# Running the row-maximum pass 9 slots ahead of the exponential pass instead of 8

### Which function is being tuned?

```python
q, k, v = Wq @ ln(x) + bq, Wk @ ctx + bk, Wv @ ctx + bv      # per entry, 16 heads x 8
dot  = einsum('bhdt,bhds->bhts', q, k) / sqrt(8)             # 256 x 256 per head
dot  = mask * dot - (1 - mask) * 1e6
amap = softmax(dot, axis=-1) * mask
x    = x + tanh(g_xattn) * einsum('bhts,bhds->bhdt', amap, v)
x    = x + tanh(g_ffn) * bitlinear(silu(bitlinear(ln(x), W1)), W2)   # FF = 1024
```

### What does the change do?

The lead goes from 8 slots to 9. The loop, and every engine's copy of it, begins at -9. The first nine steps hold max matmuls alone, and the last nine slots exp matmuls alone. Between them, an exp slot and the max slot beside it differ by an odd number, so the four matmuls of one half lie in four different row groups, where before two and two shared a group. The events that are tied to the max pass (late projections of queries and keys, split, shift) come one slot earlier against the exp pass.

```diff
     SLOTS = B * HP
     QUADS = SLOTS // 2
-    AHEAD = 8
+    AHEAD = 9
     QH = H // 4
```

### What does the profiler show before the change?

The page is one execution under the profiler, slowest core; times in us unless marked ns, Lnnn a source line. Parts: engine busy times, 40 slices in busy tenths (PEclk is TensorE's granted clock), DMA queues, the critical chain, the costliest instruction groups (busy, mean ns, idle before and its releaser), DMA issues.

```text
span 302.7 us, 3989 instructions
## 1 busy us (share of the span) xinstructions
PE 232.4 (77%) x1422; PEld 128.0 (42%) x1430; DVE 136.7 (45%) x250; ACT 115.2 (38%) x152; POOL 93.5 (31%) x208
## 2 busy tenths in 40 slices
PE   0446566999996799969978899599969968983323
PEld 0224332555762336436633365366436535423202
DVE  1626451663443524764363446653555662312330
ACT  1410018456423434455234254552445374451011
POOL 3170153700028053413082433230403223303421
PEclk9999999999999999995575656955575595556555
DMA  4589922300000014000000140000000002000000
GB/s 125 171 192 336 333 111 104 109 3 3 2 0 4 0 64 148 1 3 2 0 2 2 41 172 1 3 4 0 3 3 2 2 2 90 19 0 0 19 0 17
DMA packets 12407, 15.87 MB, mean 52 GB/s; under 512 B 1492, under 2 KB 8420, under 8 KB 12388
## 3 DMA queue, kind: packets, MB, share of 16 engines
q1 hardware_dynamic: 8260, 11.35, 11.1%
q10 hardware_dynamic: 4128, 4.26, 4.9%
HBM read 5.91 MB, written 1.05 MB: 23 GB/s over the span
## 4 chain that ended last, share of the span: by engine, by line
PE 61%; DVE 15%; POOL 8%; ACT 5%; DMA 4%; issue 4%; ACTq 1%; POOLq 1%; SPq 0%; DVEq 0%
PE ps_pv L885 12%; PE ps_exp L867 11%; PE ps_max L858 8%; DVE nmx L655 7%; PE ps_max L895 5%; PE ps_exp L768 4%; PE ps_max L943 4%; PE ps_exp L927 3%; DVE hb L709 3%; PE ps_exp L935 3%; DMA wqkv<-in_L_xattn_Wq 2%; PE ps_exp L769 2%; DMA q<-parts 2%; PE ps_exp L753 2%; PE ps_max L903 2%
## 5 line engine op out<-in xcount | busy, mean ns | idle before, releaser
L655 DVE TENSOR_REDUCE nmx<-ps_max 128x2 f32<-128x512 f32 x128 | 82.5, 687 | 73.7 <-PE ps_max L858 71.7
L530 ACT ACTIVATE probs<-ps_exp 128x1024 f32<-128x1024 f32 x64 | 65.5, 1023 | 65.2 <-PE ps_exp L867 65.1
L867 PE MATMUL ps_exp<-q,k 32*128 32x256 f32 x256 | 56.5, 448 | 11.6 <-DVE hb L709 7.5
L885 PE MATMUL ps_pv<-probs,v_aug 128*32 128x256 f32 x512 | 62.1, 576 | 0.0
L858 PE MATMUL ps_max<-k,q 32*128 32x256 f32 x256 | 49.2, 390 | 8.8 <-DMA q<-parts 4.6
L867 PEld LDWEIGHTS ps_exp<-q,k 32*128 32x128 f32 x256 | 35.1, 272 | 35.3 <-issue 16.1
L858 PEld LDWEIGHTS ps_max<-k,q 32*128 32x128 f32 x256 | 37.6, 291 | 10.8 <-DVE nmx L655 5.6
L288 POOL TENSOR_SCALAR rstd<-mv 128x1 f32<-128x1 f32 (+1 forms) x13 | 3.3, 253 | 96.2 <-DVE mv L699 74.8
L885 PEld LDWEIGHTS ps_pv<-probs,v_aug 128*32 128x32 f32 x512 | 12.4, 133 | 13.8 <-issue 11.8
L935 PE MATMUL ps_exp<-ident,hq 128*128 128x128 f16 x64 | 8.2, 309 | 11.6 <-POOL hq L386 11.6
L709 DVE SCALAR_TENSOR_TENSOR hb<-hb,ps_exp 128x1024 f32<-128x1024 f32 x8 | 9.7, 1215 | 14.7 <-ACT hb L569 14.7
(11 more groups left out here) (111 smaller groups left out, 256.8 us busy)
## 6 DMA issues: line engine op xcount, KB each, us to landing
k<-parts SPq DMA_DIRECT2D x9, 256.0 KB, 2.4
q<-parts SPq DMA_DIRECT2D x9, 256.0 KB, 2.9
w_nat<-in_L_ffn_W ACTq DMA_DIRECT2D x2, 1024.0 KB, 11.6
k<-kfix SPq DMA_DIRECT2D x4, 256.0 KB, 7.5
out<-x_sb SPq DMA_DIRECT2D x8, 128.0 KB, 1.8
k<-parts SPq DMA_DIRECT2D x6, 128.0 KB, 5.0
q<-qfix SPq DMA_DIRECT2D x3, 256.0 KB, 9.1
c_sb<-in_ctx ACTq DMA_DIRECT2D x1, 512.0 KB, 13.7
```

The lines of the kernel that those rows point to most:

```text
L530: nc.scalar.activation(probs[:, s % PROBS, :], ps_exp[:, exp_at[("exp", s)] % 2, :], ACT.Exp).then_inc(S["exp_done"], 1)
L655: nc.vector.tensor_reduce(nmx[:, b % 2, :, HP * (u // 2) + 2 * j + u % 2], ps_max[:, at % VEC, :].rearrange("t (c s) -> t c s", c=2), AX_X ...
L867: ins = nc.tensor.matmul(bank[:, o:o + T], at_rows(k4, b, h)[:, c * 128:(c + 1) * 128], at_rows(q4, b, h), start=True, stop=True)
L885: ins = nc.tensor.matmul(ps_pv[32 * j:32 * j + 32, 0:T], v_aug[:, b // 2 % 2, v0:v0 + 32], probs[:, g % PROBS, o:o + T], start=(half == 0 ...
```

### What were the times without the change?

| what | before |
|---|---|
| time, median of 3 runs | 304.83 us (300.92 to 306.83) |
| the profiled execution: its time, its span | 304.6 us, 302.7 us |
| TensorE matmul busy | 232.4 us (77%) |
| VectorE, ScalarE, GpSimd busy | 136.7, 115.2, 93.5 us |
| chain that ended last, by engine | PE 61%, DVE 15%, POOL 8%, ACT 5%, DMA 4%, issue 4% |
| its share by line | attend (L885) 12%, exp scores (L867) 11%, max scores (L858) 8%, row maxima (L655) 7% |

### Faster or slower?

The edit saved 12.1% of the run time.

| what | before | after |
|---|---|---|
| time, median of 4 runs | 303.36 us (300.92 to 306.83) | 273.64 us (264.50 to 282.97) |
| ratio | | 0.879, 95% interval 0.867 to 0.892 |
| the profiled execution: its time, its span | 304.6, 302.7 us | 282.97, 281.1 us |
| TensorE matmul busy | 232.4 us (77%) | 199.4 us (71%) |
| VectorE, ScalarE, GpSimd busy | 136.7, 115.2, 93.5 us | 134.9, 115.1, 93.8 us |

The change takes about 30 us off, where 10.8 us net (12 less 1.2) were forecast. The times after it fall into two groups, 264.5 to 267.3 and 280.0 to 283.0 us; the ratio goes by the quicker group, and the medians alone give 0.90.

What follows compares the result with a forecast made beforehand. The prediction took TensorE to set the pace where the change acts, with VectorE next. From 304.8 us it took 12 us and added 1.2 us for the start, about 294 us, with a range of 285 to 305 us.

Steps and rivals of the forecast that it cites:

- 10.8 us net (12 less 1.2): Whole kernel: 12 us saved in the slots with both passes, less 1.2 us added at the start.
- the clock taken as given: Score part of the slots: about 0.4 us saved a slot at this clock, half of that where the clock is high.
- I take half of it, 12 us: Slots with both passes: of 22 us at most, half is counted, for high clock, waits and weight loads.
- The bound of this step: Slots with both passes: two of three steps of 0.21 us or more go, 0.4 us times 55, 22 us at most.
- part of the slots wait and turn the gain into a longer wait: Slots waiting for VectorE, GpSimd or the feed-forward chain only lengthen their wait; one reason for 12 of 22 us.
- part of the slots run at the high clock: Slots with both passes: where the clock is high the saving is half of 0.4 us; one reason for 12 us.
- weight loads might keep the four groups from overlapping fully: Score matmuls of a slot: weight loads, 272 ns each, may prevent full overlap; one reason for 12 us.
- adds 1.2 us: Start: one more step of max matmuls alone, about 1.7 us, with some 0.4 us given back later.
- The row of the start on which the term rested: Start: max-only steps paced by VectorE's reductions, 0.80 us of matmuls behind 0.88 us of waiting, about 1.7 us.
- The events that moved by a slot, taken as neutral: Shift and late projection events: they only move by one slot, with no time counted for them.
- The other side, pairs of different groups still 0.21 us apart, 306 us: Score pairs: weight loads go one behind the other, leaving the longer start and costlier shift turns, 306 us; no separate chance.

Runs made afterwards that it cites:

- first pair of traces: Profiled executions of the kernel before and of the kernel with lead 9 in place of 8: 304.6 us and 282.97 us.
- the third: Third trace of the kernel after the change (lead 9 in place of 8), nothing else changed, a run of the quicker kind: 266.41 us.

### Why was the prediction wrong in size?

The direction and the mechanism of the gain were right, the size was not: 294 us with a range of 285 to 305 were forecast, 273.64 us measured. A term for TensorE's clock was missing.

**The main cause.** With an odd lead (9 in place of 8) the exp pass and the max pass of a step lie in different groups of 32 partitions, and TensorE runs all four groups at once. At the low clock a slot's eight score matmuls (its score part) take 0.73 us in place of 1.15 us; over the kernel, TensorE's score phases went from 69.0 to 45.3 us, 23.7 us less in the first pair of traces. At the high level it is 0.44 us in place of 0.66 us. Some 12 of the slots before ran at the high level, so with the clock as it was the row groups alone would save about 43 times 0.42 and 12 times 0.22, or 21 us: an estimate from these rows. The other 3 us of the 23.7 are the clock's. That it is the groups, and nothing else in the change, was shown by crossing the two: lead 8 with the max pass in the other groups took 277.65 us (265.98 to 285.31), lead 9 with both passes in the same groups 300.75 us, no faster than before.

**The step that failed: the clock taken as given.** The forecast took only the score part to become shorter, and counted the high clock only as something that halves that saving. It had no term for the time at the high level to grow. The stretches at a granted 1.0 add up to 44.4 us in both traces before, and to 71.7, 81.9 and 112.6 us in the three after. At the high level all TensorE work is quicker, not just the scores: attend went from 59.5 to 54.5 us and the other stages from 95.6 to 92.2 us in the run of 283.0 us, and to 50.1 and 80.1 us in that of 266.4 us. These 8.4 and 24.9 us are what lifted the result out of the range. The sums close: -23.7 - 5.0 - 3.4 + 10.2 = -21.9 us against a span shorter by 21.6 us for the first, and -25.4 - 9.4 - 15.5 + 12.6 = -37.7 us against 38.2 us for the third. That the clock makes the difference between the two groups of times after the change is shown by two traces of the same kernel, whose idle time is 60.9 and 63.3 us.

Why the high clock is granted for longer stays open. Five traces with two groups in use or one shared have 34 to 58 us of it, those with four groups at leads 7, 8 and 9 have 72 to 113 us, but the lead of 11, with four groups, had only 58.0 us. The row groups do not need it for their own saving: between two traces with the same 58.0 us, one with two groups and one with four, the score phases differ by about 20 us (69.4 and 49.5 us, counted from the single matmul records).

**"I take half of it, 12 us": near in size, in part by luck.** The bound of this step, 0.4 us times 55 slots or 22 us, was good: the estimate above is 21 us. The forecast halved it for three reasons. That part of the slots wait and turn the gain into a longer wait was right: TensorE's idle time grew by 10.2 us in the first trace after and by 12.6 us in the third (its waits in all were 66.9 us before, 78.0 and 80.6 us after), and these alone are about the half that was taken off. That part of the slots run at the high clock is true, and worth little (12 of them, 0.2 us each). That weight loads might keep the four groups from overlapping fully is false: the two pairs start 0.01 us apart. Score part and longer waits together come to 13.5 us in the first trace and 12.8 us in the third, close to the 12 us.

**The start, "adds 1.2 us".** It added nothing. The first exp matmul started at 42.66 us after and 42.58 us before, and the first attend at 50.06 us in place of 53.84 us. The fifth max step moved ahead of the value projection, so VectorE's statistics reached GpSimd 3.0 us earlier, and the 3.18 us in which TensorE had waited for GpSimd to split the first maxima were gone. The row of the start on which the term rested was right; the wait next to it decided. The term doesn't extend either: with a lead of 11 the first exp matmul started at 50.99 us and the kernel took 287.13 us.

**The events that moved by a slot, taken as neutral.** With the groups held they are neutral at lead 9 (300.75 us, ratio 1.008). At lead 7 they come a slot later instead, the shift transposes waited 16.2 us for GpSimd, and the kernel took 282.4 us.

**The other side, pairs of different groups still 0.21 us apart, 306 us.** It did not happen: they start 0.01 us apart. What stays serial is the work within one group: with one group shared, so that four of a slot's eight matmuls fall to it, the score part was 1.15 us again and the kernel took 296.98 us, in a range that covers most of that of the kernel before.

Part of the saving can be had back from the waits: with the feed-forward events one or two slots later the kernel took 254.69 us (250.86 to 255.77), against 273.53 us without and 304.05 us for the kernel before on the same chip. Between the quicker runs that is 14 us, and TensorE's idle time fell by 13.2 us, mostly waits for GpSimd. The same move took about 10 us off the kernel before, so most of those waits were there already and only a part came with the shorter slots.

### What carries over to other kernels?

Where small matmuls use 32 rows each, add up the matmuls of each row group between two instructions that use the whole array: the busiest group sets the length, and it pays to pair passes so that each group has its equal share, by an odd lead or by swapping the order of one pass. When TensorE's stretch between two events becomes shorter, move the stages that wait for other engines further back in the same step; here that was worth 14 us after the change and about 10 us before it. Ask of any change that shortens TensorE's work whether the clock it is granted will stay the same; no run here shows how to forecast it, and it was worth 11 to 30 us (an estimate, from the stages whose work did not change and the 3 to 5 us of the score part). And a time that TensorE sets at two clock levels needs several traces, for the same kernel differs by 17 us between them.

### What did the runs show of the hardware?

- TensorE starts a matmul of a free row group ahead of one that was issued earlier and waits for its own group. With all exp matmuls issued first, the first max pair started at 58.47 us and the second exp pair at 58.84 us, and the score part stayed at 0.74 us. The Trainium skill, TensorE: Matmul & The Clock Gate, in "Part 3: Packing small matmuls — row/col tiling", has matmuls start and end in strict order of issue; by that rule we estimate that the slot would have had a third step of 0.21 us. It had not, and the measurement decides. TensorEngine Tiling (Array Packing) of the Trainium skill says under "Key Properties" that tiles operate independently, and here the trace agrees: matmuls of different row groups start 0.01 us apart.
- The length goes by the busiest row group and not by the mean. With the eight matmuls spread 4, 4, 0, 0 or 4, 2, 2, 0 over the groups it is 1.15 us, spread 2, 2, 2, 2 it is 0.73 us, at the lower of the two clock levels. It is not in proportion to the count: the first distance within a group is 0.37 to 0.39 us and the last start stands 0.34 us ahead of attend in all of them, and only the steps between are 0.21 us (256 columns at 1.2 GHz are 0.213 us).
- Ahead of the first clock record (124.9 us into the first trace before, 76.3 us into the first after) the page shows a granted 1.00, but the starts of the score matmuls lie as far apart as at 0.5 later (score part 1.15 and 0.73 us). There the distance of starts tells the level, and the column doesn't.
